# Fused attention block: an earlier request for one weight load, and one normalisation moved within GpSimd's order

### What is the reference?

```python
mean = jnp.mean(x, axis=(1, 2, 3), keepdims=True)
var = jnp.var(x, axis=(1, 2, 3), keepdims=True)
y = (x - mean) / jnp.sqrt(var + EPS)
y = y * gn_weight[None, :, None, None] + gn_bias[None, :, None, None]
y = y.reshape(b, c, s).transpose(0, 2, 1)
qkv = y @ qkv_w.T + qkv_b
q, k, v = (heads(t) for t in jnp.split(qkv, 3, axis=-1))   # 4 heads of 128
attn = jax.nn.softmax(jnp.einsum('bhqd,bhkd->bhqk', q, k) * scale, axis=-1)
o = jnp.einsum('bhqk,bhkd->bhqd', attn, v)
o = o.transpose(0, 2, 1, 3).reshape(b, s, c) @ out_w.T + out_b
return x + o.transpose(0, 2, 1).reshape(b, c, h, w)
```

### Which lines change?

The load of head 2's weights stood at the beginning of each batch on SyncE. It is now issued for the next batch in step 7, behind the save of that step, and once ahead of the loop for the first batch. On GpSimd the normalisation of the fourth piece of x moves from behind the last two subtractions of step 4 to ahead of them.

```diff
@@ SyncE, batch(b, last) @@
-                load_weights(2, START_N + BATCH_N * b)
                 if not last:
                     sp.wait_ge(y_ready, CC * (b + 1))
                     load_x(0)
...
                     if n in (3, 5) and not last:
                         load_weights((n + 5) // 2, place.count(("vt", (n + 1) // 2, 1)))
+                    if n == 7 and not last:
+                        load_weights(2, place.count(("vt", NEXT, 1)))
                 for m in range(CC):
                     store(m, 1)
...
+            load_weights(2, START_N)
             with sp.Fori(0, BATCHES - 1) as b:
                 batch(b, False)
@@ GpSimd, batch(b, last) @@
                     if s == 4 and not last:
                         normalise(2)
+                        normalise(3)
                     if attends:
                         low_part(here, 2)
                         low_part(here, 3)
...
                         normalise(0)
                         normalise(1)
-                    if s == 4 and not last:
-                        normalise(3)
```

### What did one profiled run look like?

The page is one execution under the profiler, slowest core; times in us unless marked ns, Lnnn a source line. Parts: engine busy times, 40 slices in busy tenths (PEclk is TensorE's granted clock), DMA queues, the critical chain, the costliest instruction groups (busy, mean ns, idle before and its releaser), DMA issues.

```text
span 3368.7 us, 40263 instructions
## 1 busy us (share of the span) xinstructions
PE 2991.7 (89%) x12864; PEld 2421.9 (72%) x12864; DVE 2016.6 (60%) x2581; ACT 1477.2 (44%) x2126; POOL 1929.8 (57%) x1130
## 2 busy tenths in 40 slices
PE   5888898888988889888899988889888898888986
PEld 4777687776877768777677777768677687776875
DVE  5665655656566565665656556476565665656552
ACT  4453544534344343443534435344343544534352
POOL 4564655637556465664656547465464665637554
PEclk9999999999999999999999999999999999999998
DMA  6676777676776767767676676776766767676765
GB/s 232 217 237 200 232 214 235 219 221 210 234 242 200 235 199 237 250 197 242 209 242 220 205 253 203 230 237 206 237 216 208 244 212 238 219 222 211 231 222 162
DMA packets 265782, 747.99 MB, mean 222 GB/s; under 512 B 18720, under 2 KB 18720, under 8 KB 257312
## 3 DMA queue, kind: packets, MB, share of 16 engines
q1 hardware_dynamic: 130320, 477.16, 46.4%
q10 hardware_dynamic: 135312, 268.46, 23.5%
HBM read 437.27 MB, written 308.28 MB: 221 GB/s over the span
## 4 chain that ended last, share of the span: by engine, by line
PE 44%; DMA 23%; issue 10%; POOL 9%; SPq 5%; DVE 5%; ACT 3%; ACTq 0%; DVEq 0%; POOLq 0%
PE ring L769 22%; DMA turned<-squares_dram 14%; PE attended L769 12%; PE bank L769 10%; POOL turned L395 6%; DMA w_now<-w_split_dram 5%; DMA out_dram<-rows 3%; SPq L293 3%; SPq L327 3%; DVE neg_max L611 2%; POOL x_in L384 1%; ACT turned_hi L481 1%; DVE rows L645 1%; DVE v_lo L634 1%; DVE blocks L619 1%
## 5 line engine op out<-in xcount | busy, mean ns | idle before, releaser
L395 POOL TENSOR_TENSOR turned<-turned,turned_hi 128x1024 fp32r<-128x1024 f32 x512 | 1229.3, 2428 | 253.5 <-ACT turned_hi L481 253.4
L389 POOL TENSOR_SCALAR probs<-probs,row_scale 128x1024 f32<-128x1024 f32 x512 | 575.3, 1126 | 1139.4 <-DVE row_scale L615 1138.5
L769 PE MATMUL ring<-y_hi,w_now 128*128 128x512 f32 x3072 | 1000.1, 400 | 145.6 <-DMA w_now<-w_split_dram 136.5
L475 ACT ACTIVATE probs<-bank,neg_max 128x1024 f32<-128x1024 f32 x512 | 572.1, 1117 | 1002.7 <-DVE neg_max L611 1002.4
L769 PEld LDWEIGHTS ring<-y_hi,w_now 128*128 128x128 f32 x3072 | 596.4, 194 | 282.2 <-DMA w_now<-w_split_dram 133.8
L611 DVE TENSOR_REDUCE neg_max<-bank 128x1 f32<-128x1024 f32 x512 | 609.7, 1216 | 216.3 <-PE bank L769 205.3
L619 DVE STREAM_TRANSPOSE blocks<-probs 128x1024 f32<-128x1024 f32 x512 | 632.0, 1236 | 75.5 <-DMA squares_dram<-blocks 66.8
L481 ACT ACTIVATE turned_hi<-turned 128x1024 fp32r<-128x1024 f32 x512 | 519.4, 1052 | 320.7 <-DMA turned<-squares_dram 320.5
L769 PE MATMUL ring<-y_lo,w_now 128*128 128x512 f32 x1536 | 612.5, 399 | 0.0
L769 PE MATMUL bank<-k_hi,q_hi 128*128 128x512 f32 x1024 | 422.9, 413 | 109.0 <-ACT probs L475 104.1
L769 PE MATMUL attended<-turned_hi,v_hi 128*128 128x512 f32 x1024 | 418.4, 409 | 102.3 <-POOL turned L395 102.3
(11 more groups left out here) (57 smaller groups left out, 2739.9 us busy)
## 6 DMA issues: line engine op xcount, KB each, us to landing
squares_dram<-blocks SPq DMA_DIRECT2D x512, 512.0 KB, 8.1
turned<-squares_dram ACTq DMA_DIRECT2D x256, 1024.0 KB, 9.9
w_now<-w_split_dram SPq DMA_DIRECT2D x62, 1536.0 KB, 13.5
x_in<-x_dram SPq DMA_DIRECT2D x64, 512.0 KB, 11.2
rows<-x_dram SPq DMA_DIRECT2D x128, 256.0 KB, 6.2
out_dram<-rows SPq DMA_DIRECT2D x128, 256.0 KB, 7.6
w_split_dram<-w_now SPq DMA_DIRECT2D x2, 1536.0 KB, 9.4
blocks<-w_qkv_dram SPq DMA_DIRECT2D x2, 768.0 KB, 9.2
```

What stands on the lines that cost most here:

```text
L389: pool.tensor_scalar(probs[:, t, :], probs[:, t, :], row_scale[:, t:t + 1], 1.0, ALU.mult, ALU.mult).then_inc(probs_ready, 1)
L395: pool.tensor_tensor(turned[:, :, pair, :], turned[:, :, pair, :].bitcast(F32), turned_hi[:, :, pair, :].bitcast(F32), ALU.subtract).then_ ...
L475: act.activation(probs[:, t, :], scores_of(t), ACT.Exp, bias=neg_max[:, t:t + 1], accum_out=row_sum[:, t:t + 1]).then_inc(exp_ready, 1)
L769: done = nc.tensor.matmul(psum, left, right, start=(m == 0), stop=(m == final))
```

### How long did it take before?

| | us |
|---|---|
| median of 3 runs | 3362.88 (3361.93 to 3368.44) |
| profiled execution | 3370.49 |
| its span | 3368.7 |
| TensorE busy | 2991.7 (89%) |
| VectorE busy | 2016.6 (60%) |
| GpSimd busy | 1929.8 (57%) |
| ScalarE busy | 1477.2 (44%) |
| DMA, mean | 222 GB/s |

### What happened to the run time?

Faster: a run takes 5.8% less time than it did.

| | us |
|---|---|
| median of 3 runs after | 3171.04 (3158.57 to 3175.68) |
| median of 3 runs before | 3362.88 (3361.93 to 3368.44) |
| ratio after to before | 0.9417, 95% interval 0.9372 to 0.9463 |
| profiled execution after | 3158.57, its span 3156.8 |
| TensorE busy after | 2947.6 (93%) |

The kernel became 192 us (5.8%) faster, 12.8 us for each of the 15 batches that follow the first. The profiled execution is the fastest of the three, so its span has lost more than the medians: 3368.7 - 3156.8 = 211.9 us. Of these, 44.1 us are busy time of TensorE (2991.7 to 2947.6, the same 12,864 matmuls), and 167.8 us its idle time.

The account below looks back on a forecast made before the run. The prediction took TensorE to bound the kernel: 3362.9 - 108 (weight load: 153 us at most, less 3 us per batch) - 30 (normalisation) = 3225 us, range 3185 to 3290.

Parts of the forecast that it names:

- the two mechanisms: TensorE's wait for head 2's weights vanishes, 108 us net; the normalisation moves into a GpSimd gap, 30 us.
- the term that was taken off for competition: End of a batch: 1.5 MB compete with stores, row loads and `turned`, and work reached sooner gains little; 3 us per batch.
- The wait vanishes in 15 of 16 batches, 15 x 8.5 us: TensorE's wait for the weights in `w_now`, 8.5 us a time, vanishes in all batches but the first.
- 1.7 us more per wait for the clock: TensorE's first nine matmuls behind the wait, at clock 0.50, take 0.42 against 0.23 us each: 1.7 us more per wait.
- The normalisation fits in GpSimd's gap of 3.40 us, and VectorE can use 2 us of it: Before GpSimd's subtractions: the 3.20 us normalisation fits the gap; TensorE's wait for the exponentials shrinks by 15 x 2 = 30 us.
- The way in which it could have ended slower: End of a batch: 1.5 MB delay row loads and `turned`, over 11 us per batch; about 3385 us; chance of slower 0.03.
- DMA being free at the head of a batch: Rival in the follow-up runs: `turned` and x load unhindered; an added copy there brings back 50 us or more; no chance given.

### Why was the prediction right in its direction and too small?

The main cause of the outcome is the wait for head 2's weights. TensorE stood still for them once per batch, 136.5 us over the run in 16 times, because SyncE's fixed order put the load behind the last output stores and row loads. Issued in step 7 it lands long before it is needed (12.1 us to land, issued 43.5 us ahead, in the batch read), and the wait is 7.0 us, that of the first batch. With this load moved alone, the kernel took 3205.78 instead of 3369.84 us on the same chip: 164 us less, or 4.9% of the 5.8% that the whole change gives. With the normalisation moved alone it took 3329.48 us, 40 us less; together the two would give 6.2%, and the 5.8% measured agrees with that within its interval (5.4 to 6.3%).

The forecast was 3225 us with a range of 3185 to 3290, and 3171 us were measured, below the range. The direction and the two mechanisms were right; the term that was taken off for competition was not. A gain of 138 us was forecast and 192 us came: of the missing 54 us, some 38 lie in that term, about 10 in the price of the clock and about 10 in the normalisation. These come from the runs of the two parts, which in sum give 12 us more than the whole. Point by point:

- "The wait vanishes in 15 of 16 batches, 15 x 8.5 us": right. 128 us were forecast, the trace shows 129.5 us.
- "1.7 us more per wait for the clock", which is granted at 0.50 right behind the wait, 26 us in all: right in its mechanism, too small. TensorE's busy time fell by 35.1 us with the load moved alone, 2.3 us per batch. The forecast compared only the first nine matmuls behind the wait with those that followed; the whole group of 36 took 10.42 us behind the wait and takes 8.16 us now.
- "I take off 3 us per batch", 45 us in all, for competition at the end of a batch and for what TensorE reaches sooner: this is the step that failed. With the load moved alone, the other waits of TensorE grew by 6.8 us in all, 0.5 us per batch. The competition exists: with the whole change VectorE waits 1.8 us per batch for the rows of x, which it did not before. But a wait of VectorE is not one of TensorE as long as TensorE has a free bank of `ring`, its three buffers for products, to write to: its wait for a bank behind those rows was 1.4 us in the whole run. The forecast charged the one as the other. An added copy of 1.5 MB in step 7 showed that this slack has an end: VectorE then waited 5.9 us per batch, TensorE 3.0 us for a bank, and the kernel was 78 us slower than with the change as it is.
- "The normalisation fits in GpSimd's gap of 3.40 us, and VectorE can use 2 us of it", 30 us in all: right in its mechanism, a little too small. VectorE is through the fourth piece 2.2 us sooner after it began the first; moved alone the normalisation gave 40 us: 27.1 us in the wait for the exponentials, 6.6 us in that for `turned`, 4.4 us in busy time. The last two had not been counted. The forecast took the normalisation at 3.20 us; in the gap it took 1.20 us. How much of the 2.2 us comes from its shorter time and how much from its place was not separated.
- The way in which it could have ended slower, more than 11 us per batch lost to late rows and `turned`, did not come; even with the added copy it was 5.2 us per batch. The sum for it was also off: the gains before any loss were 153 + 30 = 183 us, or 12.2 us per batch, so 12 to 13 us lost in all give 3360 to 3375 us and not 3385.

By the runs of the parts alone, the load was forecast 56 us too small (108 against 164) and the normalisation 10 us (30 against 40). That a large part of the gain came from DMA being free at the head of a batch rather than from the wait is ruled out: with 1.5 MB copied there in each batch the kernel still took 3182.88 us, 94% of the gain.

### What carries over to other kernels?

In a queue that issues in one fixed order, look for a load whose slot is free long before its place in the order: what it waits for is the order, and the chain of waits shows stores and their landing ahead of it. Price a wait of TensorE with the slow matmuls behind it, by a whole group before and after rather than by the first few. Here the competition that the moved transfer brought cost only what passed through the buffers between the engine that waited and the engine that bounds; follow such a wait to that engine before taking it off the sum.

### What did the runs show of the hardware?

The same normalisation of 128 x 1024 fp32 took 3.20 us on GpSimd while VectorE made `y_lo` from two operands in SBUF, and 1.20 us in its new place, ahead of those passes. GpSimd's total for the 64 normalisations fell from 108.4 to 78.4 us. VectorE's passes did not gain by it: one that ran wholly beside the long normalisation (from 1647.73) took 1.28 us, and the 64 took 116.6 us before and 117.0 us after. The pass that was slow began beside GpSimd's second subtraction for `turned`: 3.38 us before (from 1644.43) and 3.39 us after (from 1542.60), against 1.27 us for the two that follow it after the change, when GpSimd does nothing. The Trainium skill ("SBUF — State Buffer", section "Who interferes with whom") states that a VectorE instruction with two SBUF inputs contends with a GpSimd instruction that reads SBUF; the trace agrees, with 3.20 against 1.20 us for GpSimd's normalisation and 3.38 against 1.27 us for VectorE's pass.
